# Second attention's vector steps in two parts with a later mask, and written-out sends, in a two-layer routed transformer kernel

## The edit

In second attention VectorE's list is put in a new order in two parts: the first ends with both layer norms and `products`, the second holds the head sums, the statistics, the new state and a reciprocal. There are eight drains in a step where there were five. `causal` also waits for `a1_ln1` of the same step, which `normalise1` signals at the end of the first part. On ScalarE `root_heads` moves behind `copy_x2`, and `roots` moves ahead of `copy_x1` and `copy_qkv`.

In the expert phases there are four `YT` tiles with a semaphore each, the addition behind each wait and the drain of GpSimd are gone, the sends are written out in place of a loop, and the second half of the last sequence's scatters goes between the first sends.

```diff
-        YT = [sb(f"YT{u}", [P, ROWS // P, D]) for u in range(2)]
+        YT = [sb(f"YT{m}", [P, ROWS // P, D]) for m in range(UNROLL)]
...
-        def wait_apart(eng, signal, value, settle=True):
-            if settle:
-                eng.drain()
-            word, n = words[eng is not nc.vector], next(spots)
-            eng.wait_ge(signal, value)
-            eng.tensor_tensor(word[:, n:n + 1], word[:, 0:1], word[:, 0:1], ALU.add)
...
-            def scatter(i):
+            def scatter(i, own=range(T)):
                 g.wait_ge(s("a0_idx"), i + 1)
-                for t in range(T * (i % 2), T * (i % 2) + T):
+                for t in own:
+                    t += T * (i % 2)
...
+            def send_all(n, between=None):
+                for i in range(LEAD[n], LEAD[n] + JOBS[0] // UNROLL):
                     for m in range(UNROLL):
                         u = m % 2
-                        wait_apart(g, s(f"b{n}_ysb{u}"), use(i, m) + 1, settle=(m == 0))
+                        if between is not None:
+                            between(UNROLL * i + m)
+                        g.wait_ge(s(f"b{n}_ysb{u}"), use(i, m) + 1)
...
-                                                 YT[u][:, a_, :], None, bounds_check=2 * TOKENS - 1,
-                                                 oob_is_err=False).then_inc(s(f"b{n}_st{u}"), 16)
+                                                 YT[m][:, a_, :], None, bounds_check=2 * TOKENS - 1,
+                                                 oob_is_err=False).then_inc(s(f"b{n}_st{m}"), 16)
...
-            for i in range(SEQS):
+            for i in range(SEQS - 1):
                 scatter(i)
-            send_all(0)
+            def last_sequence(job):
+                half = T // 2
+                if job <= half:
+                    scatter(SEQS - 1, range(half) if job == 0 else [half + job - 1])
+            send_all(0, last_sequence)
...
                     def causal(i, t):
                         need(g, s("a1_sqr"), i, t + 1)
+                        need(g, s("a1_ln1"), i, t + 7)
...
                     stage(1, features)
-                    stage(4, root_heads)
                     stage(2, high)
                     stage(1, squares)
                     stage(0, copy_z)
                     stage(-4, copy_logits)
+                    stage(-3, copy_x2)
+                    stage(4, root_heads)
                     stage(2, copy_q)
-                    stage(-3, copy_x2)
+                    roots()
                     stage(6, copy_x1)
                     stage(5, copy_qkv)
                     stage(-8, copy_sums)
-                    roots()
...
+                    wait_earlier(v, s(f"b{n}_st{m}"), 32 * (i - LEAD[n]))   # in aim
...
+                    stage(-1, add_attention)
+                    stage(3, newton_heads(0))
+                    stage(8, add_expert(0))
+                    routes(stage, 0)
+                    v.drain()
+                    stage(3, newton_heads(1))
+                    stage(8, add_expert(1))
+                    stage(2, product0a)
+                    inverse()
+                    routes(stage, 1)
+                    v.drain()
                     stage(3, newton_heads(2))
-                    stage(2, sum_k)
+                    newton_both(0)
+                    stage(2, product0b)
+                    routes(stage, 2)
+                    v.drain()
+                    stage(3, scale_heads)
+                    newton_both(1)
+                    routes(stage, 3)
+                    v.drain()
+                    stage(3, turn)
+                    newton_both(2)
+                    routes(stage, 4)
+                    v.drain()
+                    stage(3, add_turned)
+                    stage(-2, normalise2)
+                    stage(7, normalise1)
+                    stage(2, products)
+                    v.drain()
                     stage(4, sum_squares)
...
+                    stage(8, stats1)
+                    stage(3, sum_k)
                     v.drain()
...
                     stage(-1, stats2)
...
+                    stage(8, moments1)
+                    stage(0, new_state)
                     v.drain()
...
                     stage(-1, moments2)
...
                     stage(4, inverse_heads)
```

More of the change, by code:

```diff
@@ L184, in program @@
                 s(f"{name}{n}")
-            for name in ("xt cols h sig act y ysb st", "xt cols h act y ysb st")[n].split():
+            for name in ("xt cols h sig act y ysb", "xt cols h act y ysb")[n].split():
                 for u in range(2):
@@ L188, in program @@
             for m in range(UNROLL):
+                s(f"b{n}_st{m}")
+            for m in range(UNROLL):
                 for name in "x w spot".split():
                     s(f"b{n}_{name}{m}")
-        words = [sb(f"word{n}", [1, 128]) for n in range(2)]
-        spots = itertools.count(1)
         block_ = ctx.enter_context(nc.Block())
-        def wait_apart(eng, signal, value, settle=True):
-            if settle:
-                eng.drain()
-            word, n = words[eng is not nc.vector], next(spots)
-            eng.wait_ge(signal, value)
-            eng.tensor_tensor(word[:, n:n + 1], word[:, 0:1], word[:, 0:1], ALU.add)
         LAST = (JOBS[0] // UNROLL - 1, JOBS[1] // UNROLL - 1)
@@ L520, in _ @@
                 load_group(i)
-            for u in range(2):
-                sp.wait_ge(s(f"b0_st{u}"), 32 * (JOBS[0] // 2))
+            for m in range(UNROLL):
+                sp.wait_ge(s(f"b0_st{m}"), 32 * (JOBS[0] // UNROLL))
             def body(i):
@@ L559, in load_got_pair @@
                 if p == 0:
-                    for u in range(2):
-                        sp.wait_ge(s(f"b1_st{u}"), 32 * (JOBS[0] // 2))
+                    for m in range(UNROLL):
+                        sp.wait_ge(s(f"b1_st{m}"), 32 * (JOBS[0] // UNROLL))
                 if p >= 8:
@@ L596, in _ @@
             g.memset(vpad[:, :, :, :].rearrange("p t g c -> p (t g c)"), 0.0)
-            g.memset(words[1][:, :], 0.0)
             g.memset(pads[:, :, :], 0.0)
@@ L609, in scatter @@
                                              xn2[:, t, 0:XW], None).then_inc(s(f"a0_scat{i % 2}"), 16)
[L611 to L615, removed]
+            def send_all(n, between=None):
+                for i in range(LEAD[n], LEAD[n] + JOBS[0] // UNROLL):
                     for m in range(UNROLL):
                         u = m % 2
-                        wait_apart(g, s(f"b{n}_ysb{u}"), use(i, m) + 1, settle=(m == 0))
+                        if between is not None:
+                            between(UNROLL * i + m)
+                        g.wait_ge(s(f"b{n}_ysb{u}"), use(i, m) + 1)
                         for a_ in range(ROWS // P):
                             g.indirect_dma_start(ys[n], bass.IndirectOffsetOnAxis(spot[m][:, a_:a_ + 1], 0),
-                                                 YT[u][:, a_, :], None, bounds_check=2 * TOKENS - 1,
-                                                 oob_is_err=False).then_inc(s(f"b{n}_st{u}"), 16)
-                every_group(g, n, send_group)
-            for i in range(SEQS):
+                                                 YT[m][:, a_, :], None, bounds_check=2 * TOKENS - 1,
+                                                 oob_is_err=False).then_inc(s(f"b{n}_st{m}"), 16)
+            for i in range(SEQS - 1):
                 scatter(i)
-            send_all(0)
+            def last_sequence(job):
[3 more added lines that the diff above has]
+            send_all(0, last_sequence)
             def body(i):
@@ L840, in _ @@
             v.memset(ones3[:, :], 1.0)
-            v.memset(words[0][:, :], 0.0)
             v.memset(eps1[:, :], EPS)
@@ L1014, in finish @@
                     v.wait_ge(s(f"b{n}_y{u}"), k + 1)
-                    sent = min(k - 2 * LEAD[n], JOBS[0] // 2) if isinstance(k, int) else k - 2 * LEAD[n]
-                    wait_earlier(v, s(f"b{n}_st{u}"), 32 * sent)
+                    sent = min(i - LEAD[n], JOBS[0] // UNROLL) if isinstance(i, int) else i - LEAD[n]
+                    wait_earlier(v, s(f"b{n}_st{m}"), 32 * sent)
                     bt = BT[0] if n == 0 else BT[m]
-                    v.tensor_tensor(YT[u][:, :, :], banks[6 + u][:, 0:ROWS].rearrange("p (a d) -> p a d", d=D),
+                    v.tensor_tensor(YT[m][:, :, :], banks[6 + u][:, 0:ROWS].rearrange("p (a d) -> p a d", d=D),
                                     bt[:, :].unsqueeze(1).broadcast_to([P, ROWS // P, D]), ALU.add)\
@@ L1024, in finish @@
                         v.drain()
-                        v.tensor_tensor(rows, rows, YT[u][:, :, :], ALU.add)
+                        v.tensor_tensor(rows, rows, YT[m][:, :, :], ALU.add)
                 def aim(i, m):
@@ L1250, in step @@
+                    stage(3, sum_k)
                     v.drain()
-                    stage(8, add_expert(1))
-                    newton_both(0)
```

(9 more changed lines are left out.)

## What the kernel has to compute

```
x = x + linear_attention(layernorm(x))     # 16 heads of 8, exp features
x = x + routed_ffn(layernorm(x))           # top 2 of 8 experts, gated, 256 hidden
n = layernorm(x); x = x + n + attn2(n)     # see below
x = x + ffn2(layernorm(x))                 # top 2 of 8 experts + a shared one, 512 hidden

attn2: q, k = rope(rmsnorm(q)), rope(rmsnorm(k)); scores = q @ k.T
       pattern = square(scores / 8) * causal;  z = pattern @ v;  z @ Wo.T
```

## The kernel as it stood

| | before |
|---|---|
| time, median of 3 (lowest, highest) | 1567.71 us (1564.3, 1573.17) |
| profiled execution, its own time / its span | 1575.97 us / 1574.2 us |
| mean granted TensorE clock | 0.941 of full |
| PE, PEld, DVE busy | 1313.9, 1045.8, 1026.1 us |
| ACT, POOL busy | 721.1, 702.9 us |
| chain that ended last: DVE, issue, POOL, PE | 37%, 25%, 15%, 9% |

### Its profile

One profiled execution on the slowest core, in us unless ns is written; L12 is line 12 of the kernel. 1 busy time (PEld: TensorE's weight loads), 2 busy tenths in 40 slices (PEclk: granted clock), 3 DMA queues, 4 the chain that ended last, 5 costly groups with the idle time before them and its releaser, 6 DMA issues.

```text
span 1574.2 us, 40873 instructions
## 1 busy us (share of the span) xinstructions
PE 1313.9 (83%) x13792; PEld 1045.8 (66%) x13792; DVE 1026.1 (65%) x3847; ACT 721.1 (46%) x2207; POOL 702.9 (45%) x760
## 2 busy tenths in 40 slices
PE   4887886659998848898888888888878999999997
PEld 1555554448887725565656655565667999889887
DVE  5888877434554459999999999999742222222268
ACT  1322231112222227777777777777633444444443
POOL 1034554755666532222445444444670555555500
PEclk9999897779999968999999999999988999999999
DMA  4000111345665520011111111111187777777776
GB/s 140 4 29 28 40 40 37 111 142 141 164 161 142 141 59 7 24 26 27 40 44 38 43 40 41 40 40 32 37 219 182 221 230 224 212 216 215 208 198 174
DMA packets 151529, 163.63 MB, mean 104 GB/s; under 512 B 20019, under 2 KB 122299, under 8 KB 151378
## 3 DMA queue, kind: packets, MB, share of 16 engines
q1 hardware_dynamic: 133970, 127.79, 30.1%
q0 software_dynamic: 17408, 33.87, 6.3%
HBM read 116.96 MB, written 46.70 MB: 104 GB/s over the span
## 4 chain that ended last, share of the span: by engine, by line
DVE 37%; issue 25%; POOL 15%; PE 9%; DVEq 7%; POOLq 4%; ACT 2%; DMA 1%; SPq 0%
POOL ys L620 11%; DVE turned L1188 7%; POOLq L201 3%; DVE X L1144 2%; DVE WT L1208 2%; POOL xs L608 2%; PE bank L1355 2%; PE bank L1361 2%; POOL word L204 2%; DVE scaled L1191 2%; DVEq L1278 1%; DVE qk L1180 1%; DVEq L1250 1%; POOL xs L643 1%; DVE bn L1149 1%
## 5 line engine op out<-in xcount | busy, mean ns | idle before, releaser
L1398 PE MATMUL bank<-XC,WT 128*128 128x256 f32 x1408 | 345.6, 389 | 27.1 <-DVE XC L1050 26.9
L620 POOL DMA_INDIRECT ys<-YT,spot x288 | 285.3, 990 | 93.3 <-issue 93.3
L1398 PEld LDWEIGHTS bank<-XC,WT 128*128 128x128 f32 x1408 | 259.5, 194 | 64.1 <-DVE XC L1050 34.7
L1018 DVE TENSOR_TENSOR YT<-bank,BT 128x256 f32<-128x256 f32 x176 | 74.5, 423 | 325.1 <-DMA ys<-YT,spot 214.6
L674 ACT ACTIVATE HT<-bank,WT 128x256 f32<-128x256 f32 x416 | 174.3, 470 | 239.6 <-PE bank L1398 237.1
L635 POOL TENSOR_SCALAR_AFFINE_SELECT score<-score 128x2048 f32<-128x2048 f32 x64 | 129.5, 2024 | 305.7 <-ACT score L759 305.7
L1409 PEld LDWEIGHTS bank<-WT,HT 128*128 128x128 f32 x1664 | 202.0, 192 | 5.3
L608 POOL DMA_INDIRECT xs<-xn,idx x128 | 123.1, 962 | 183.3 <-DVE idx L364 144.8
L1409 PE MATMUL bank<-WT,HT 128*128 128x128 f32 x1664 | 202.4, 275 | 0.0
L672 ACT ACTIVATE SG<-bank,WT 128x256 f32<-128x256 f32 x144 | 60.4, 471 | 214.7 <-PE bank L1398 214.7
L643 POOL DMA_INDIRECT xs<-xn,idx x128 | 132.3, 1034 | 43.8 <-issue 30.8
(11 more groups left out here) (233 smaller groups left out, 2496.7 us busy)
## 6 DMA issues: line engine op xcount, KB each, us to landing
WT<-w_exp SPq DMA_DIRECT2D x88, 514.5 KB, 3.7
XT<-xs SPq DMA_DIRECT2D x144, 130.0 KB, 2.7
WT<-w_exp SPq DMA_DIRECT2D x72, 258.5 KB, 2.8
got<-ys SPq DMA_DIRECT2D x64, 128.0 KB, 2.9
BT<-b_out SPq DMA_DIRECT2D x89, 64.0 KB, 4.1
ys<-YT,spot POOLq DMA_INDIRECT x288
X<-x_in SPq DMA_DIRECT2D x8, 512.0 KB, 4.2
xs<-xn,idx POOLq DMA_INDIRECT x256, 2.4
```

Source lines behind the costliest of these rows:

```text
L620: g.indirect_dma_start(ys[n], bass.IndirectOffsetOnAxis(spot[m][:, a_:a_ + 1], 0), YT[u][:, a_, :], None, bounds_check=2 * TOKENS - 1, oob ...
L1018: v.tensor_tensor(YT[u][:, :, :], banks[6 + u][:, 0:ROWS].rearrange("p (a d) -> p a d", d=D), bt[:, :].unsqueeze(1).broadcast_to([P, ROWS ...
L1398: last = pe.matmul(hp[:, c, :], WT[m][:, P * cc:P * (cc + 1)], XC[u], start=True, stop=True)
```

## A guess before measuring

It took VectorE to bound second attention, GpSimd's sends to pace the first expert phase and TensorE to bound the second; 1567.7 - 50 (attention) - 30 (sends) = 1488 us, range 1455 to 1535.

## Measured

Faster: a run takes 4.7% less time than it did.

The kernel after takes 1498.55 us (1497.59 to 1500.38), beside 1569.01 us for the kernel before in the same comparison: a ratio of 0.9525, 95% interval 0.9492 to 0.9557. The forecast was 1488 us with a range of 1455 to 1535.

A forecast was written before the change was run, and what follows sets the result against it.

The forecast's parts named there:

- Second attention is bound by VectorE, held for 77 us: Second attention: VectorE busy 94.9 of 100 us, its turns held by GpSimd's mask for 77 us over 620 to 1120 us.
- Reductions, statistics and a PSUM read run beside the mask: Second attention: the mask, started after the layer norms, would run beside products, reductions, statistics and a PSUM read without holding them.
- Three more drains cost about 20 us, so VectorE can give 57, and 50 come: Second attention: three more drains, 0.1 us each in some 70 steps, cost about 20 us; VectorE could give 57, 50 predicted.
- TensorE waits 55.0 us for the residual add, and behind that its own work is next: Second attention: TensorE waits 55.0 us for the residual add ahead of the mix; its own work then caps the gain near there.
- the next scores: Second attention: the roots put before the scalar copies may delay the next scores a little; no size given.
- The sends are paced by GpSimd; TensorE caps the gain at 25 us, and 5 more come from sends between the scatters: First expert phase: GpSimd paces sends; TensorE, busy 36.5 of 40 us, leaves 25 us, plus some 5 from sends between scatters.
- The second expert phase: nothing there: Second expert phase: bound by TensorE, so no gain was expected.
- The strongest way to slower: Second attention: mask holds reductions and statistics too, drains add 20 us, late mask 65; about 1623 us; slower given 0.06.

## Afterwards

### Why the prediction was right in its size, and which of its steps were off

The main cause in second attention is a hold. In the kernel before GpSimd's causal mask (2.02 us on a 128x2048 tile) began just as VectorE turned to the rotation of q and k, and VectorE stood still until the mask ended: its 128 turn instructions took 221 ns at best and 2094 ns when held. In the kernel after the longest takes 315 ns, and from the first turn to the last the turns add to 31.4 us where they added to 108.2. The Trainium skill, page "SBUF — State Buffer", section "Who interferes with whom", has VectorE's second pair of SBUF ports shared with GpSimd, lets an instruction with two inputs in SBUF, as the turn is, contend with a GpSimd instruction that reads SBUF, and has whoever starts first keep the pair for its whole instruction. By that rule, this trace agrees: 2.09 us for a turn beside a 2.02 us mask.

That it is the hold and not the new order by itself was shown from both sides. The kernel after without the mask's new wait took 1567.9 us, 69 us more, and a layer norm of 0.34 us became 2.03 us; VectorE was busy 58 us longer in the stage, and TensorE's granted clock there was 0.93 in place of 0.97, so a part of the 69 may be the clock's. The kernel before with that wait but in the old order took 1567.2 us in one run, beside 1574.5, and a newton step of 0.19 us became 1.82. In both the hold had only moved. With the wait and the order together, and the old sends, the kernel took 1534.2 us, again beside 1574.5.

The main cause in the expert phase is GpSimd's drain ahead of every four jobs. Put back into the kernel after, alone, it made 1529.4 us of 1498.6, and second attention began at 586.1 us, beside 587.0 before and 556.4 after. Up to 4.7 of these 29.7 us may come from where the first drain was put back, ahead of the last scatters. A drain costs 2.98 - 0.30 = 2.7 us a group, and GpSimd had no such time to give: eight sends take it 8 x 1.29 = 10.3 us, and TensorE about 11.4 (in the kernel after the sends of one job follow those of the last after 2.84 us, while TensorE is busy 40 of 40 us). Without the drain TensorE sets the pace; with it GpSimd does, at 13.0 us, and at 12.9 in the kernel before.

Point by point:

- "Second attention is bound by VectorE, held for 77 us": right. VectorE's busy time from first to last turn fell from 498.4 of 528 us to 424.9 of 487, and the turns' own times by 77 us, from 108.2 to 31.4.
- "Reductions, statistics and a PSUM read run beside the mask": right. Under the mask at 850.84 us they took 0.42, 0.28, 0.27 and 0.29 us, as they do elsewhere.
- "Three more drains cost about 20 us, so VectorE can give 57, and 50 come": the term that was mis-sized, 50 us where 41 came. From first to last turn VectorE's busy time fell by 73.6 us, but its idle time rose by 32.6 and not by 20, which leaves 41 us, the stage's gain (528.5 - 487.3). Half of that rise are waits that the sum had not counted and that hardly existed before: 9.0 us for TensorE ahead of the residual add, 4.4 for the routing sums copied by ScalarE, 2.6 for the head roots moved behind another copy. The other half, some 17 us, has no releaser in the trace and lies where the drains are. So the 20 us were near in size, though the count was off: a step has four more drains and not three.
- "TensorE waits 55.0 us for the residual add, and behind that its own work is next": the first half is right: of 55.6 us of that wait from first to last turn nothing is left, and TensorE is busy 452.9 of 487 us. The second half holds in part: behind the wait stood TensorE's own work, and waits for ScalarE too, 10.5 us for the squares (19.1 before), 8.5 for the copied layer norm that stands behind the moved roots, 6.3 for the squared queries among the features. The 8.5 us are the delay of "the next scores" by the roots that the prediction named and gave no price. ScalarE's new order was not tried apart.
- "The sends are paced by GpSimd; TensorE caps the gain at 25 us, and 5 more come from sends between the scatters": the sum of 30 met the 30.6 us by which second attention starts earlier, and that it met it so closely is partly luck. The pace and the cap are right: TensorE is now busy 40 of 40 us. But of the two costs named, the additions and the idle time behind drains, the additions matter little: without them, but with the drain, four jobs took 13.0 us beside 12.9. The 5 us for the early sends are not shown. The first send starts at 311.8 us beside 318.1, but in the three traces with the old sends it started anywhere from 318.1 to 325.0 and the last one at 565.3 to 568.1, and no run took that part of the change out alone.
- "The second expert phase: nothing there": 3.8 us in the two traces, and it belongs to the new sends: from the last turn to the end it took 453.1 to 455.2 us in the five traces that have them, 458.7 to 461.7 in the three that have the old ones. It is neither the drain (453.5 us with the drain put back) nor the number of tiles (453.1 us with two of them). The additions or the loop are left, and were not tried apart.

The kernel after took 1498.6 us and not the forecast 1488. The traces put 8.8 us of that on second attention, which gave 41.2 of its 50 us; 0.6 and 3.8 us came back in the two expert phases. The rest is not of the kernels' making: the traces differ by 5.1 us more than the times do (75.6 and 70.5), and the kernel before was 1.3 us slower in the comparison than in the times that the forecast started from.

The strongest way to slower, that reductions are held too, did not come about. What a hold costs in the new order is shown by the run without the mask's wait: 1567.9 us, beside 1534.1 us for the old order with the same sends, so the new order without the wait is 34 us worse than no change to second attention at all. Why it is so much worse was not tried; TensorE's granted clock in the stage was 0.93 there and 0.98 in the old order.

The four result tiles carried nothing: with two of them the kernel took 1498.2 us. The wait that looked like a shortage of tiles (214.6 us of VectorE waiting for sends out of them) fell to 33.0 us with two tiles still, once GpSimd was no longer late.

### What to carry to other kernels

When a VectorE instruction's mean is several times its minimum and it ends with a GpSimd instruction, count it as held, and look for a place in VectorE's list where reductions, statistics and PSUM reads stand together for as long as the GpSimd instruction lasts; moving either side alone only changed which instruction was held here. When an engine waits for another's buffers, ask first whether the other is late for a reason of its own: here one drain for four jobs cost 31 us, and twice the buffers gained nothing. And a stage freed of its bound moves to the next one: TensorE went from 84 to 95% busy between 900 and 1000 us, which leaves 5 us in 100 to be had there by relieving VectorE further.

### What the runs showed of the hardware

- The hold also takes a fp32 layer norm (one tile, two scalar columns, SBUF to SBUF): 2.03 us in place of 0.34. The Trainium skill, page "SBUF — State Buffer", section "Who interferes with whom", counts tensor_scalar, which this is, with those that can take both port pairs when their operands allow it, and tensor_reduce with those that never contend on this chip; by that rule, the traces agree: two tensor_reduce under a mask took 0.42 and 0.27 us, as without one.
- The hold works the other way too. A mask that starts while VectorE's products (0.68 us) are under way takes 2.33 us, and 2.58 us when both start together (857.28 and 857.31 us), where it takes 2.00 alone; over all 64 masks the mean is 2.29 us in the kernel after and 2.02 in the kernel before. The products keep their 0.68 us in both.
- A drain of GpSimd behind indirect DMAs costs far more than its own entry: 1.29 to 1.67 us of it in the chain, and 2.98 us from the end of one DMA to the start of the next, beside 0.30 us without it. Where one stood behind a long run of scatters the gap was 9.96 us. Why the rest is lost was not tried.
